# The last two steps of the first FFN: gates, ups, then four steps' downs; decays and output-matrix preparation moved

## The chip, the cores and the metric

The kernel runs as one launch on all eight NeuronCores of one Trainium2 chip, every core with its own half row of the batch. The metric is the device time of the slowest core, in microseconds (us).

## The reference

The program is one macaron block on x of shape (4, 256, 256):

```
x = x + 0.5 * ffn(layernorm(x))
x = x + attn(layernorm(x))          # RWKV-like: token mix, r k v g, scan with decay, Wo, layernorm
x = x + 0.5 * ffn(layernorm(x))
```

The FFN adds 16 routed experts of width 176 (6 of 16 per token, picked by groups) and two shared ones. Each is a gated product: silu(h Wg) * (h Wu), times the token's weight for that expert, times the down matrix. In the attention, w = exp(-exp(time_decay)) is the decay of the scan, and the output is layernorm(o * g @ Wo) * ln_w + ln_b.

## The kernel before

A core holds 128 tokens of its own and the 128 ahead of them or, in the first half, stand-ins (OWN and PRE), 256 columns in the first FFN. All expert weights together are 25 tiles of 128 hidden units. Every fp32 product is made as three matmuls of a high and a low part (`three`, L1135 to L1138), so each weight piece is split into `w_hi` (ScalarE, L553) and `w_lo` (VectorE, L782).

The first FFN runs in 14 steps (`STEPS_1`). Most steps hold two tiles (512 columns); steps 12 and 13, the last two, hold one tile each (256 columns). A step s goes through the engines so:

- TensorE: `gate_up(s, GATE)` into PSUM bank G[s % 2], `gate_up(s, UP)` into U[s % 2] (6 matmuls each for one tile, 12 for two).
- ScalarE: `silu(s)` from G to `sil` (L561).
- GpSimd: `scale(s)` times the token's expert weight (L427).
- VectorE: `product(s)` with U into bank T[s % 2] (L803).
- ScalarE: `it_high(s)` rounds T into `it_hi`, slot s % 2 of two (L578); it waits until the down of step s - 2 has read the slot.
- VectorE: `it_low(s)` makes the rest, `it_lo` (L833).
- TensorE: `down(s)` adds into Y[OWN] and Y[PRE] (6 matmuls for one tile, 12 for two).

Each engine runs its instructions in the order in which the code writes them, and waits by semaphores. TensorE's order at the end of the first FFN is gates 12, ups 12, down 10, gates 13, ups 13, down 11, down 12, down 13 (L1365 to L1370). ScalarE's is silu 13, `it_high(12)`, the load of the Exp table (`load_table(1)`, L506), `it_high(13)`, `decays` (three small activations, L580 to L586), the load of the Sqrt table (L642 to L652). `decays` waits for `decay_cut` 2, which GpSimd gives after `scale(13)` and one instruction on `power_t` (L433 to L436).

VectorE's order is in L986 to L999: the `prep_norm` calls take mean and variance of rows that the final layernorm needs (ln_b and the two halves of `wo`), `piece_low` splits weights. Then `add_ffn` adds Y to x, the attention's norm follows, and TensorE turns the tokens (L1147). `keep_clock` (L1253) issues matmuls that nothing reads.

`prep_weights` (L935) makes `neg_wo`, `neg_x` and the output matrix times ln_w in two halves (`wz`, L943) and its mean (`neg_wz`, L947). It stands after `v_low` and ahead of the scan's first `outer(0)` (L1080 to L1084). The scan works by batches: TensorE spreads v (`spread_v`), VectorE multiplies (`outer`, L1029) and scans (L1037), GpSimd multiplies by r.

Of the kernel before, what the change touches and what calls it, by code (L numbers as in the profile page):

```python
# [21 lines left out]
F32 = mybir.dt.float32  # L22
F32R = mybir.dt.float32r
ALU = mybir.AluOpType
# [3 lines left out]
P = 128  # L28
CORES = 8
BATCH, SEQ, C = 4, 256, 256  # L30
K = C // P
# [26 lines left out]
STEPS_1 = len(PAIRS)  # L58
# [74 lines left out]
def macaron(nc, x_d, w_d, aw_d, c_d, decay_rows_d, times_d, out_d):  # L133
    ctx = ExitStack()
    with ctx:
# [37 lines left out]
        at = [0]  # L173
# [124 lines left out]
        def half(bank, i):  # L298
            return bank[:, i * C:(i + 1) * C]
# [53 lines left out]
        def scaled_before(s):  # L353
            return sum(routed(q) for q in range(LATE[0] + 1, s))

        def inter_of(s):

            if s < STEPS_1:
                return T[s % 2][:, 0:width(s)]
            return inter[:, s % NR, 0:width(s)]  # L360
# [7 lines left out]
        def wait_all_split(engine):  # L368
            engine.wait_ge(lo_done, PIECES)
# [130 lines left out]
        def _(act):  # L500
# [3 lines left out]
            def load_table(n, function):  # L504

                nc.scalar.activation(warm[:, n:n + 1], eps[:], function)  # L506
# [60 lines left out]
            def it_high(s):  # L567
                if s == LATE[0]:
                    act.wait_ge(first_scaled, 1)
                elif s < STEPS_1:  # L570
                    act.wait_ge(inter_done, s + 1)
                else:
                    act.wait_ge(turned, s - STEPS_1 + 1)
                if s >= TR:
                    act.wait_ge(down_done, s - TR + 1)
                n = width(s)
                src = T[s % 2][:, 0:n]
                nc.scalar.copy(it_hi[:, s % TR, 0:n], src).then_inc(it_hi_done, 1)  # L578

            def decays():  # L580

                act.wait_ge(decay_cut, 2)
                nc.scalar.activation(lam[:], lam[:], ACT.Exp).then_inc(lam_done, 1)
                act.wait_ge(lam_done, 1)
                nc.scalar.activation(lam_neg[:], lam[:], ACT.Copy, scale=-1.0).then_inc(lam_done, 1)
                nc.scalar.activation(decay[:], lam[:], ACT.Exp, scale=-1.0).then_inc(decay_done, 1)  # L586
# [54 lines left out]

            for s in range(6, STEPS_1):  # L642
                silu(s)
                it_high(s - 1)
                for i in pieces_in(s):
                    piece_high(i)
                if SPREAD_AT <= s < SPREAD_AT + 3:
                    spread_matrices(s - SPREAD_AT)
            load_table(1, ACT.Exp)
            it_high(STEPS_1 - 1)  # L650
            decays()
            load_table(2, ACT.Sqrt)  # L652


# [75 lines left out]
        def _(dve):  # L730
# [45 lines left out]
            def piece_low(i):  # L776
                _, n = piece_at(i)
                if i:
                    dve.wait_ge(hi_done, i)
                else:  # L780
                    dve.wait_ge(first_hi_done, 1)
                nc.vector.tensor_tensor(piece(w_lo, i), raw[:, i % RAW, 0:n], piece(w_hi, i).bitcast(F32),  # L782
                                        ALU.subtract).then_inc(lo_done, 1)
# [43 lines left out]
            def it_low(s):  # L827
                dve.wait_ge(it_hi_done, s + 1)
                if s >= TR:
                    dve.wait_ge(down_done, s - TR + 1)  # L830
                n = width(s)
                src = T[s % 2][:, 0:n]
                nc.vector.tensor_tensor(it_lo[:, s % TR, 0:n], src, it_hi[:, s % TR, 0:n].bitcast(F32),  # L833
                                        ALU.subtract).then_inc(it_lo_done, 1)

            def route(again, early, grouped, midway, later):
# [92 lines left out]
            def prep_norm(n, src):  # L929

                nc.vector.bn_stats(prep_stats[:, n, :], src).then_inc(prep_stat, 1)
                dve.wait_ge(prep_stat, n + 1)
                nc.vector.bn_aggr(prep_mv[:, n, :], prep_stats[:, n, :]).then_inc(prep_mean, 1)

            def prep_weights():  # L935

                dve.wait_ge(prep_mean, 1 + K)
                nc.vector.tensor_scalar(neg_wo[:], prep_mv[:, 1:, 0], -1.0, None, ALU.mult).then_inc(wo_mean, 1)
                dve.wait_ge(ln_mv, N_A0 + 1)
                nc.vector.scalar_tensor_tensor(out=neg_x[:], in0=prep_mv[:, 0, 0:1], scalar=-1.0, in1=mv[:, N_A0 % 2, 0:1],  # L940
                                               op0=ALU.mult, op1=ALU.subtract).then_inc(x_mean, 1)
                for k in range(K):
                    nc.vector.scalar_tensor_tensor(out=wz[:, k, :], in0=wo[:, k, :], scalar=prep_mv[:, 1 + k, 0:1],  # L943
                                                   in1=ln_w, op0=ALU.subtract, op1=ALU.mult,
                                                   accum_out=wz_total[:, k:k + 1]).then_inc(wz_made, 1)
                dve.wait_ge(wz_made, K)
                nc.vector.tensor_scalar(neg_wz[:], wz_total[:], -1.0 / C, None, ALU.mult).then_inc(wz_mean, 1)  # L947

# [34 lines left out]
            piece_low(9)  # L983
            it_low(4)
            piece_low(10)
            for s in range(6, STEPS_1):  # L986
                if s < STEPS_1 - 1:
                    product(s)
                else:
                    dve.wait_ge(c_loaded, 16)  # L990
                    prep_norm(0, ln_b)
                it_low(s - 1)
                for i in pieces_in(s):
                    piece_low(i)
            product(STEPS_1 - 1)
            dve.wait_ge(aw_loaded, 16)
            prep_norm(1, wo[:, 0, :])
            it_low(STEPS_1 - 1)
            prep_norm(2, wo[:, 1, :])  # L999

# [5 lines left out]
            for t in (OWN, PRE):  # L1006
                dve.wait_ge(cb_turned, 1)
                norm_scale(N_A0 + t, x[:, t, :], h[:, t, :], ln_h)

            wait_all_split(dve)  # L1010
            dve.wait_ge(ha_done, 1)
            dve.wait_ge(ha_pre, 1)
# [12 lines left out]
            def outer(b):  # L1025

                dve.wait_ge(vb_done, b + 1)
                bank = values_of(b).rearrange("p (u k t) -> p u k t", u=UB, k=K)
                nc.vector.tensor_tensor(bank, all_units(ks[:, :, 0:P]), bank, ALU.mult).then_inc(kv_done, 1)  # L1029

            def scan(b, first, units):

                dve.wait_ge(kv_done, b + 1)
                if b >= 2:
                    dve.wait_ge(rs_done, b - 1)
                part, cols = slice(first * K, (first + units) * K), slice(first * K * P, (first + units) * K * P)
                nc.vector.tensor_tensor_scan(  # L1037
                    state[:, b % 2, part].rearrange("p u t -> p (u t)"),
                    decay_t[:, part].rearrange("p u t -> p (u t)"),
                    values_of(b)[:, cols], 0.0, ALU.mult, ALU.add).then_inc(scan_done, 1)  # L1040
# [37 lines left out]
            dve.wait_ge(pads_set, 3)  # L1078

            v_low()  # L1080
            prep_weights()
            dve.wait_ge(dt_done, K)
            dve.wait_ge(k_out, 1)
            outer(0)  # L1084
            scan(0, 0, UB)
            outer(1)
            for b in range(1, SPLIT_AT):
                outer(b + 1)
# [45 lines left out]
        def _(pe):  # L1134
# [91 lines left out]
            def down(s):  # L1226
                pe.wait_ge(it_lo_done, s + 1)
                if s < STEPS_1:
                    tiles, at, passes = PAIRS[s], SEQ, 2
                else:  # L1230
                    tiles, at, passes = range(FIRST[s - STEPS_1], FIRST[s - STEPS_1 + 1]), P, 1
                    if s == STEPS_1:

                        pe.wait_ge(og_done, 1)
                for n, tile in enumerate(tiles):
                    c = chunk_of(tile)
                    wait_split(pe, piece_of(c, DOWN))
                    off = piece_at(piece_of(c, DOWN))[0] + (tile - FIRST[c]) * C
                    cols = slice(off, off + C)
                    order = (PRE, OWN) if s == STEPS_1 - 1 else range(passes)  # L1240
                    for t in order:
                        rows = slice(n * at + t * P, n * at + (t + 1) * P)
                        mm = three(half(Y[t], 0), it_hi[:, s % TR, rows], it_lo[:, s % TR, rows],
                                   w_hi[:, cols], w_lo[:, cols], n == 0 and s in (0, STEPS_1),
                                   tile == TILES - 1)
                        if s == STEPS_1 - 1 and t == PRE:
                            mm.then_inc(pre_down_done, 1)
                mm.then_inc(down_done, 1)
# [113 lines left out]
                gate_up(s, UP)  # L1362
            down(2)
            down(3)
            for s in range(6, STEPS_1):  # L1365
                gate_up(s, GATE)
                gate_up(s, UP)
                down(s - 2)
            down(STEPS_1 - 2)
            down(STEPS_1 - 1)  # L1370


            keep_clock(G[1], ident, WARM_NORM)
# [139 lines left out]
```

## Time and profile before

| | us |
|---|---|
| median of three runs | 127.47 (127.44 to 127.8) |
| the profiled execution's own time | 127.42 |
| its span, slowest core (core 5) | 125.3 |
| spans of the eight cores | 123.9 to 125.3 |

The profile is of the slowest core. The span runs from its first to its last instruction; 2.12 us of the execution's own time lie around it. TensorE is busy in 93% of the span, though ends of matmuls are modelled. Positions in time are from the span's start. A timeline row gives start, duration, engine, line, operation, out<-in, shape and count, and in brackets the idle time ahead of it with what ended it.

### The profile page before, as it was taken

Reading aid. Unit: us, or ns where it says so; the run is one execution under the profiler, and the core shown is the slowest. Engines: PE = TensorE matmul, PEld = TensorE weight load, DVE = VectorE, ACT = ScalarE, POOL = GpSimd, SP = SyncE. Lnnn points to the kernel's source line nnn. Section 1 sums busy time; section 2 is a strip of 40 time slices with the busy share of each in tenths; the row PEclk is TensorE's granted clock in tenths of the full one; section 3 lists DMA queues with packets and bytes.
Section 4 is the critical chain, followed back from the end, with each engine's and each line's share of the span. In section 5 each row is a group of like instructions: output and inputs, shape, how many; then the busy total and the mean of one; then the engine's idle time right before and its main releaser. Section 6 shows DMA issues by size and latency. Waiting matters only on the chain.

```text
span 125.3 us, 2365 instructions; the slowest of 8 cores (123.9 to 125.3 us)
## 1 busy us (share of the span) xinstructions
PE 116.8 (93%) x860; PEld 106.4 (85%) x860; DVE 85.5 (68%) x180; ACT 66.6 (53%) x124; POOL 44.5 (36%) x54
## 2 busy tenths in 40 slices
PE   5999999999999999998998996998899999999991
PEld 5889899999899999998987895675589888898990
DVE  0667899869786696658886999999377762440451
ACT  4466882596744864684675789805045323232320
POOL 4010000472516433444597367979000043033200
PEclk9999999999999999999999999999999999999999
DMA  3999997764688327992000000000000000000001
GB/s 90 198 256 265 318 326 191 186 173 160 165 285 240 103 59 203 260 347 98 5 0 0 0 0 5 3 0 3 0 0 0 5 0 0 0 0 0 5 0 42
DMA packets 4187, 12.50 MB, mean 100 GB/s; under 512 B 592, under 2 KB 1232, under 8 KB 4048
## 3 DMA queue, kind: packets, MB, share of 16 engines
q1 hardware_dynamic: 3888, 12.19, 33.8%
q10 hardware_dynamic: 288, 0.16, 0.4%
q8 instruction: 7, 0.11, 0.4%
q14 instruction: 4, 0.03, 0.1%
HBM read 12.22 MB, written 0.13 MB: 99 GB/s over the span
## 4 chain that ended last, share of the span: by engine, by line
PE 33%; issue 19%; DVE 15%; POOL 14%; DMA 8%; ACT 7%; SPq 1%; POOLq 0%; DVEq 0%
POOL sil L427 12%; DMA raw<-in_w 8%; PE G L1201 5%; PE U L1201 5%; PE Y L1136 4%; PE Y L1138 3%; PE Y L1137 3%; DVE w_lo L782 3%; PE G L1205 2%; PE U L1205 2%; DVE raw L1037 2%; PE T L1217 2%; ACT L506 2%; DVE turned_sb L833 2%; DVE stats L743 1%
## 5 line engine op out<-in xcount | busy, mean ns | idle before, releaser
L427 POOL TENSOR_TENSOR sil<-sil,cb 128x512 f32<-128x512 f32 (+1 forms) x11 | 16.6, 1517 | 37.2 <-ACT sil L561 22.2
L782 DVE TENSOR_TENSOR w_lo<-raw,w_hi 128x1024 fp32r<-128x1024 f32 (+2 forms) x21 | 22.9, 1102 | 0.9 <-ACT w_hi L553 0.8
L1136 PE MATMUL Y<-w_hi,turned_sb 128*128 128x256 f32 x75 | 21.9, 291 | 0.9 <-DVE w_lo L782 0.4
L1137 PE MATMUL Y<-w_hi,turned_sb 128*128 128x256 f32 x75 | 20.9, 279 | 0.0
L1138 PE MATMUL Y<-w_lo,turned_sb 128*128 128x256 f32 x75 | 20.9, 278 | 0.0
L553 ACT CAST w_hi<-raw 128x1024 fp32r<-128x1024 f32 (+2 forms) x20 | 19.1, 973 | 2.8 <-DMA raw<-in_w 2.8
L578 ACT CAST turned_sb<-T 128x512 fp32r<-128x512 f32 (+2 forms) x21 | 11.3, 539 | 10.5 <-PE T L1217 8.3
L1136 PEld LDWEIGHTS Y<-w_hi,turned_sb 128*128 128x128 f32 x75 | 14.1, 188 | 1.9 <-DVE turned_sb L833 1.0
L803 DVE TENSOR_TENSOR T<-sil,U 128x512 f32<-128x512 f32 (+1 forms) x14 | 8.9, 637 | 10.0 <-POOL sil L427 9.8
L427 POOL TENSOR_TENSOR sil<-sil,comb 128x512 f32<-128x512 f32 (+1 forms) x5 | 5.4, 1076 | 25.9 <-ACT sil L564 25.9
L561 ACT ACTIVATE sil<-G 128x512 f32<-128x512 f32 (+1 forms) x14 | 7.8, 555 | 12.7 <-PE G L1138 12.6
L833 DVE TENSOR_TENSOR turned_sb<-T,turned_sb 128x512 fp32r<-128x512 f32 (+2 forms) x21 | 13.2, 628 | 1.9 <-ACT turned_sb L578 1.8
L1136 PE MATMUL U<-h_hi,w_hi 128*128 128x256 f32 x50 | 14.2, 283 | 0.3 <-DVE w_lo L782 0.3
L1137 PEld LDWEIGHTS Y<-w_hi,turned_sb 128*128 128x128 f32 x75 | 14.1, 188 | 0.0
L1138 PEld LDWEIGHTS Y<-w_lo,turned_sb 128*128 128x128 f32 x75 | 14.1, 188 | 0.0
L1138 PE MATMUL U<-h_lo,w_hi 128*128 128x256 f32 x50 | 13.9, 278 | 0.0
L1137 PE MATMUL U<-h_hi,w_lo 128*128 128x256 f32 x50 | 13.9, 278 | 0.0
L806 DVE SCALAR_TENSOR_TENSOR raw<-U,rstd,sil 128x512 f32<-128x512 f32 (+2 forms) x7 | 4.9, 694 | 12.2 <-POOL sil L427 11.4
L1136 PE MATMUL G<-h_hi,w_hi 128*128 128x256 f32 x44 | 12.4, 282 | 0.0
L1138 PE MATMUL G<-h_lo,w_hi 128*128 128x256 f32 x44 | 12.2, 278 | 0.0
L1137 PE MATMUL G<-h_hi,w_lo 128*128 128x256 f32 x44 | 12.2, 278 | 0.0
L1136 PEld LDWEIGHTS U<-h_hi,w_hi 128*128 128x128 f32 x50 | 9.4, 187 | 0.6 <-issue 0.4
(203 smaller groups left out, 271.6 us busy)
## 6 DMA issues: line engine op xcount, KB each, us to landing
raw<-in_w SPq DMA_DIRECT2D x15, 512.0 KB, 5.1
aw<-in_aw SPq DMA_DIRECT2D x1, 1280.0 KB, 10.0
raw<-in_w SPq DMA_DIRECT2D x3, 384.0 KB, 7.1
raw<-in_w SPq DMA_DIRECT2D x3, 256.0 KB, 3.7
cst<-in_consts SPq DMA_DIRECT2D x1, 514.5 KB, 6.8
x<-in_x ACTq DMA_DIRECT2D x1, 128.0 KB, 3.4
x<-in_x SPq DMA_DIRECT2D x1, 128.0 KB, 3.2
power_t<-in_decay_rows SPq DMA_DIRECT2D x1, 128.0 KB, 6.7
```

The lines of the kernel that those rows point to most:

```text
L427: nc.gpsimd.tensor_tensor(by, by, weight, ALU.mult).then_inc(scaled_done, 1)
L553: nc.scalar.copy(piece(w_hi, i), raw[:, i % RAW, 0:n]).then_inc(hi_done, 1)
L561: nc.scalar.activation(sil[:, s % SR, 0:n], G[s % 2][:, 0:n], ACT.Silu).then_inc(sil_done, 1)
L578: nc.scalar.copy(it_hi[:, s % TR, 0:n], src).then_inc(it_hi_done, 1)
L782: nc.vector.tensor_tensor(piece(w_lo, i), raw[:, i % RAW, 0:n], piece(w_hi, i).bitcast(F32), ALU.subtract).then_inc(lo_done, 1)
L803: nc.vector.tensor_tensor(inter_of(s), sil[:, s % SR, 0:n], U[s % 2][:, 0:n], ALU.mult).then_inc(inter_done, 1)
L833: nc.vector.tensor_tensor(it_lo[:, s % TR, 0:n], src, it_hi[:, s % TR, 0:n].bitcast(F32), ALU.subtract).then_inc(it_lo_done, 1)
L1136: nc.tensor.matmul(out, m_h, w_h, start=first, stop=False)
L1137: nc.tensor.matmul(out, m_l, w_h, start=False, stop=False)
L1138: return nc.tensor.matmul(out, m_h, w_l, start=False, stop=last)
L1201: nc.tensor.matmul(out, h_hi[:, k, 0:P], columns(part, c, gu)[:, k, :], start=(k == 0 and part is w_hi), stop=False)
L1205: mm = nc.tensor.matmul(out, h_lo[:, k, 0:P], columns(w_hi, c, gu)[:, k, :], start=False, stop=(k == K - 1))
```

## The change

TensorE makes the gates of steps 12 and 13, then both steps' ups, then the downs of steps 10 to 13 in a row. The products of steps 12 and 13 lie side by side in slot 0 of `it_hi` and `it_lo` (`turned_at`: step 13 at column 256), so both wait for down 10 alone. ScalarE makes silu 13 directly after piece 20's high part, then loads Exp, runs `decays`, and only then `it_high(12)` and `it_high(13)`. VectorE makes `it_low(11)` and `piece_low(20)` ahead of `product(12)` and `product(13)`. Of `prep_weights`, the negated means and the first half of `wz` come after the attention's norm and ahead of the wait for the turned tokens; the second half stays after `v_low`; the mean of `wz` comes after the first scan.

```diff
+        def turned_at(s):
+            if s == STEPS_1 - 1:
+                return (s - 1) % TR, width(s - 1)
+            return s % TR, 0
...
                 if s >= TR:
-                    act.wait_ge(down_done, s - TR + 1)
+                    act.wait_ge(down_done, (s - 1 if s == STEPS_1 - 1 else s) - TR + 1)
...
-                nc.scalar.copy(it_hi[:, s % TR, 0:n], src).then_inc(it_hi_done, 1)
+                nc.scalar.copy(it_hi[:, slot, at:at + n], src).then_inc(it_hi_done, 1)
...
                 silu(s)
-                it_high(s - 1)
+                if s < STEPS_1 - 1:
+                    it_high(s - 1)
...
             load_table(1, ACT.Exp)
+            decays()
+            it_high(STEPS_1 - 2)
             it_high(STEPS_1 - 1)
-            decays()
             load_table(2, ACT.Sqrt)
...
-            for s in range(6, STEPS_1):
-                if s < STEPS_1 - 1:
+            for s in range(6, STEPS_1 - 1):
+                if s < STEPS_1 - 2:
                     product(s)
-                else:
-                    dve.wait_ge(c_loaded, 16)
-                    prep_norm(0, ln_b)
                 it_low(s - 1)
                 for i in pieces_in(s):
                     piece_low(i)
+            dve.wait_ge(c_loaded, 16)
+            prep_norm(0, ln_b)
+            product(STEPS_1 - 2)
             product(STEPS_1 - 1)
             dve.wait_ge(aw_loaded, 16)
             prep_norm(1, wo[:, 0, :])
+            it_low(STEPS_1 - 2)
             it_low(STEPS_1 - 1)
             prep_norm(2, wo[:, 1, :])
...
+            prep_weights()
             wait_all_split(dve)
             dve.wait_ge(ha_done, 1)
...
             v_low()
-            prep_weights()
+            scale_output(1)
             dve.wait_ge(dt_done, K)
             dve.wait_ge(k_out, 1)
             outer(0)
             scan(0, 0, UB)
+            output_mean()
             outer(1)
...
-            for s in range(6, STEPS_1):
+            for s in range(6, STEPS_1 - 2):
                 gate_up(s, GATE)
                 gate_up(s, UP)
                 down(s - 2)
-            down(STEPS_1 - 2)
-            down(STEPS_1 - 1)
+            for gu in (GATE, UP):
+                for s in (STEPS_1 - 2, STEPS_1 - 1):
+                    gate_up(s, gu)
+            for s in range(STEPS_1 - 4, STEPS_1):
+                down(s)
```

`prep_weights` now makes `neg_wo`, `neg_x` and `scale_output(0)`; `scale_output(k)` is the instruction of L943 for one half, and `output_mean` is L946 and L947.

## Rows read from the trace of the kernel before

**Rows 1.** The page: busy us, share of the span and instructions of each engine.

```profile
PE 116.8 (93%) x860; PEld 106.4 (85%) x860; DVE 85.5 (68%) x180; ACT 66.6 (53%) x124; POOL 44.5 (36%) x54
```

**Rows 2.** Busy time in one stretch: length, then PE, PEld, DVE, ACT, POOL, clock, DMA.

```profile
56.13:64.30 8.17, 7.49 (x63) 7.11 (x61) 6.45 (x16) 5.14 (x12) 4.63 (x6) 1.00 0.12 48
```

**Rows 3.** The chain of waits, 56 to 66 us: start, length, what.

```profile
61.13 1.28 ACT L506
```

**Rows 4.** Timeline of TensorE, steps 12 and 13 and their downs.

```profile
56.13 0.28 PE L1136 MATMUL G<-h_hi,w_hi 128*128 128x256 f32 x1
...
57.43 0.28 PE L1138 MATMUL U<-h_lo,w_hi 128*128 128x256 f32 x1
58.12 0.36 PE L1136 MATMUL Y<-w_hi,turned_sb 128*128 128x256 f32 x1 [0.41 <-DVE w_lo L782]
...
62.24 0.28 PE L1138 MATMUL Y<-w_lo,turned_sb 128*128 128x256 f32 x1
...
62.95 0.28 PE L1138 MATMUL Y<-w_lo,turned_sb 128*128 128x256 f32 x1
63.50 0.39 PE L1136 MATMUL Y<-w_hi,turned_sb 128*128 128x256 f32 x1 [0.27 <-DVE turned_sb L833]
63.72 0.28 PE L1137 MATMUL Y<-w_hi,turned_sb 128*128 128x256 f32 x1
...
64.30 2.17 PE L1253 MATMUL G<-ident 128*128 128x128 f32 x18
```

**Rows 5.** Timeline of ScalarE, same stretch.

```profile
57.79 0.63 ACT L553 CAST w_hi<-raw 128x512 fp32r<-128x512 f32 x1
60.46 0.38 ACT L561 ACTIVATE sil<-G 128x256 f32<-128x256 f32 x1 [2.04 <-PE G L1138]
...
62.61 0.37 ACT L578 CAST turned_sb<-T 128x256 fp32r<-128x256 f32 x1
62.88 0.21 ACT L583 ACTIVATE lam<-lam 128x2 f32<-128x2 f32 x1
...
63.23 0.19 ACT L586 ACTIVATE decay<-lam 128x2 f32<-128x2 f32 x1
```

**Rows 6.** Timeline of GpSimd, same stretch.

```profile
57.51 1.06 POOL L427 TENSOR_TENSOR sil<-sil,cb 128x256 f32<-128x256 f32 x1 [1.98 <-ACT sil L561]
...
60.93 0.74 POOL L427 TENSOR_TENSOR sil<-sil,cb 128x256 f32<-128x256 f32 x1 [2.17 <-ACT sil L561]
61.63 0.85 POOL L436 TENSOR_SCALAR power_t<-power_t 128x256 f32<-128x256 f32 x1
```

**Rows 7.** Timeline of VectorE, same stretch.

```profile
56.77 1.21 DVE L782 TENSOR_TENSOR w_lo<-raw,w_hi 128x1024 fp32r<-128x1024 f32 x1
...
58.94 0.68 DVE L833 TENSOR_TENSOR turned_sb<-T,turned_sb 128x512 fp32r<-128x512 f32 x1
59.54 0.68 DVE L782 TENSOR_TENSOR w_lo<-raw,w_hi 128x512 fp32r<-128x512 f32 x1
...
64.15 0.77 DVE L925 SCALAR_TENSOR_TENSOR x<-Y,x 128x256 f32<-128x256 f32 x2 [0.16 <-PE Y L1138]
```

**Rows 8.** All instructions of GpSimd's line L427: shortest, median, longest in ns.

```profile
L427 POOL TENSOR_TENSOR sil<-sil,cb x11: 736/1437/2009, 22.7 to 60.9; 128x512 f32<-128x512 f32 x9, 128x256 f32<-128x256 f32 x2
```

**Rows 9.** Timeline of VectorE from the turned tokens into the scan.

```profile
68.28 0.43 DVE L1013 TENSOR_TENSOR raw<-raw 128x256 f32<-128x256 f32 x1 [1.04 <-ACT raw L662]
...
70.72 0.16 DVE L938 TENSOR_SCALAR neg_wo<-prep_mv 128x2 f32<-128x2 f32 x1
...
71.26 0.48 DVE L943 SCALAR_TENSOR_TENSOR sil<-aw,prep_mv,cst 128x256 f32<-128x256 f32 x1
...
71.89 0.70 DVE L1029 TENSOR_TENSOR G<-raw,G 128x512 f32<-128x512 f32 x1
...
78.45 0.70 DVE L1029 TENSOR_TENSOR G<-raw,G 128x512 f32<-128x512 f32 x1 [0.18 <-PE G L1295]
```

**Rows 10.** Timeline of TensorE: the last matmul of the first spread of v.

```profile
71.38 0.28 PE L1295 MATMUL G<-v_lo,spread_sb 128*128 128x256 f32 x1
```

More of the change, by code:

```diff
@@ L574, in it_high @@
                 if s >= TR:
-                    act.wait_ge(down_done, s - TR + 1)
+                    act.wait_ge(down_done, (s - 1 if s == STEPS_1 - 1 else s) - TR + 1)
+                slot, at = turned_at(s)
                 n = width(s)
                 src = T[s % 2][:, 0:n]
-                nc.scalar.copy(it_hi[:, s % TR, 0:n], src).then_inc(it_hi_done, 1)
+                nc.scalar.copy(it_hi[:, slot, at:at + n], src).then_inc(it_hi_done, 1)
             def decays():
@@ L829, in it_low @@
                 if s >= TR:
-                    dve.wait_ge(down_done, s - TR + 1)
+                    dve.wait_ge(down_done, (s - 1 if s == STEPS_1 - 1 else s) - TR + 1)
+                slot, at = turned_at(s)
                 n = width(s)
                 src = T[s % 2][:, 0:n]
-                nc.vector.tensor_tensor(it_lo[:, s % TR, 0:n], src, it_hi[:, s % TR, 0:n].bitcast(F32),
+                nc.vector.tensor_tensor(it_lo[:, slot, at:at + n], src, it_hi[:, slot, at:at + n].bitcast(F32),
                                         ALU.subtract).then_inc(it_lo_done, 1)
@@ L941, in prep_weights, with scale_output, output_mean @@
                                                op0=ALU.mult, op1=ALU.subtract).then_inc(x_mean, 1)
[L942 to L945, printed above, removed]
+                scale_output(0)
+            def scale_output(k):
+                nc.vector.scalar_tensor_tensor(out=wz[:, k, :], in0=wo[:, k, :], scalar=prep_mv[:, 1 + k, 0:1],
+                                               in1=ln_w, op0=ALU.subtract, op1=ALU.mult,
+                                               accum_out=wz_total[:, k:k + 1]).then_inc(wz_made, 1)
+            def output_mean():
                 dve.wait_ge(wz_made, K)
@@ L1240, in down @@
                     order = (PRE, OWN) if s == STEPS_1 - 1 else range(passes)
+                    slot, first = turned_at(s)
                     for t in order:
-                        rows = slice(n * at + t * P, n * at + (t + 1) * P)
-                        mm = three(half(Y[t], 0), it_hi[:, s % TR, rows], it_lo[:, s % TR, rows],
+                        rows = slice(first + n * at + t * P, first + n * at + (t + 1) * P)
+                        mm = three(half(Y[t], 0), it_hi[:, slot, rows], it_lo[:, slot, rows],
                                    w_hi[:, cols], w_lo[:, cols], n == 0 and s in (0, STEPS_1),
```

## The prediction

> **What bounds the kernel now.** The page comes first: TensorE is busy in 93% of the span [rows 1], so an edit gains where TensorE stands still, or where the chain leaves it. Next the stretch that the change reorders, from step 12's first gate to the first matmul of `keep_clock`: 8.17 us, of which 7.49 busy, at a granted clock of 1.00 [rows 2]. The timeline of TensorE shows two holes in it [rows 4]. The last up of step 12 starts at 57.43 and down 10 only at 58.12: it needs the low part of weight piece 19, which VectorE ends at 56.77 + 1.21 = 57.98 [rows 7]. Down 12 issues its last matmul at 62.95 and down 13 starts at 63.50. The chain of waits says why: the Exp table load stands in it [rows 3], and behind it `it_high(13)` and `it_low(13)`. `it_high(13)` couldn't start much before 62.61 without the load either: it waits for down 11 to free its slot, whose last matmul ends at 62.24 + 0.28 = 62.52 [rows 4, 5]. From down 13 on the chain goes through `add_ffn` at 64.15 into the norm, so what is gained here should reach the end; no transfer of weights is left behind it (DMA share 0.12 in this stretch) [rows 2].
>
> **TensorE's new order.** The matmuls stay 60: 24 of gates and ups, 12 for each of downs 10 and 11, 6 for each of downs 12 and 13. Their spacing is (57.43 - 56.13) / 11 = 0.118 us and (62.95 - 62.24) / 6 = 0.118, elsewhere a little less: I take 0.117. After a wait the second follows 63.72 - 63.50 = 0.22 after the first, 0.10 more [rows 4]. The two holes cost 58.12 - 57.55 = 0.57 and 63.50 - 63.07 = 0.43, with two restarts some 1.15 to 1.2. In the new order the 24 gates and ups take 56.13 to 58.94, so piece 19 (57.98) is ready for down 10. Down 10 ends its issue at 60.34, down 11 at 61.75. Both downs have their operands early: steps 10 and 11's products don't move, and `it_low(11)` comes directly after piece 19's low part, about 57.95 to 58.6, by 0.68 us [rows 7]. Without any wait `keep_clock` would start at 61.75 + 12 x 0.117 = 63.15, 1.15 before 64.30.
>
> **Does step 12 reach down 12 by 61.75?** This decides the size, and it hangs on a queue: ScalarE now has `decays` ahead of `it_high(12)`, and `decays` waits for GpSimd's `scale(13)` and its cut of `power_t`.
>
> - Gate 13 is ready at about 57.8. ScalarE is then at piece 20's high part (57.79, 0.63), so silu 13 runs at 58.3 to 58.7 by its 0.38 [rows 5]. The Exp load and its first use then take 1.3 + 0.2, to about 60.15 (the 1.28 of [rows 3]), ahead of GpSimd, so they cost nothing.
> - GpSimd starts `scale(13)` at 58.77. This size took 0.74 once and 1.06 once [rows 6]. The longer one ran beside `w_lo` work of VectorE (56.77 to 57.98); here `piece_low(20)` would run at about 58.5 to 59.2, as `it_low(11)` stands ahead of it [rows 7]. I take 1.0, with ends 0.74 and, if it must sit out the whole 0.68 as well, 1.42. The cut follows with 0.85. So `decay_cut` 2 comes at about 60.6 (ends 60.3 and 61.0).
> - `decays` needs from 62.88 to 63.23 + 0.19, with overlap 0.5 [rows 5]: `it_high(12)` starts at 60.66 + 0.5 = 61.16. Down 10, which frees the slot, is done at 60.34 + 0.16 = 60.5 and is no longer the limit.
> - From `it_high` to the first matmul of its down it was 63.50 - 62.61 = 0.89 [rows 4, 5]. Down 12 starts at 62.05, 0.30 late. `it_high(13)` and `it_low(13)` follow by 0.28 and 0.4, done at 62.3, inside down 12's 0.8 us: down 13 doesn't wait.
>
> `keep_clock` then starts at 62.05 + 0.22 + 11 x 0.117 = 63.56 instead of 64.30: **0.74 us gained**. `prep_norm(2)` ends at about 62.9, ahead of `add_ffn` at about 63.4. Sqrt's load runs from about 61.8 to 63.3, and the norm's root is not wanted before 64.9.
>
> The Trainium skill (page SBUF — State Buffer, section "Who interferes with whom") says that a VectorE instruction with two SBUF inputs contends with a GpSimd instruction that reads SBUF, and that the later one is blocked for the other's whole length. `piece_low` reads `raw` and `w_hi`, both in SBUF, and 1.06 against 0.74 us in [rows 6] agrees in kind, though the longer row lost 0.32 of the 0.47 us that a full block would give. By full blocking `scale(13)` would end 0.1 later than I take it and the gain would be 0.64. It is the rule that speaks against putting `piece_low(20)` beside `scale(13)`.
>
> **The output matrix.** VectorE stands idle for 1.04 us ahead of L1013, waiting for ScalarE's copy of the turned tokens [rows 9]. What moves there took 71.26 - 70.72 = 0.54 us, two tiny instructions and a half of `wz` [rows 9]. It costs 0 as long as that hole stands, and 0.54 without it. The hole ends where ScalarE's copies end, which this edit doesn't touch. Later, `outer(0)` started at 71.89 behind all of `prep_weights` [rows 9]; now only one half stands before it, but its operand comes from the first spread of v, done at 71.38 + 0.28 = 71.66 [rows 10]. It gains 71.89 - 71.70 = 0.19; the mean of `wz`, now behind the first scan, gives back what it took before, 71.89 less the end of the second half's issue at about 71.78, so 0.11. What is left, 0.08, is lost at 78.45, where VectorE waits for TensorE's spread [rows 9], whose own order hangs on the r projection and ScalarE and doesn't move by this edit. I take 0, with ends of 0.1 gained and 0.1 lost.
>
> **Sum.** Against the profiled execution: 127.42 - 0.74 = 126.68. The median of the runs shown is 0.05 above it, so the forecast is 126.7. The new slots and waits issue no instruction of their own. Less than 0.3%, 0.38 us, can't be told from no change.
>
> **The rivals.**
>
> - *The forecast with a late down 12* (gain 0.5 to 1.0, 126.7), 0.60.
> - *No wait at all before down 12*: GpSimd runs `scale(13)` in 0.74 and ScalarE follows tighter. For it: the undisturbed row [rows 6]; against: even then `it_high(12)` is at 60.87 and down 12 at 61.76, on the edge. 127.42 - 1.15 = 126.27, with the scan's 0.1 126.2. 0.17.
> - *GpSimd sits out all of piece 20's split.* `scale(13)` takes 1.42, down 12 starts 0.42 later, gain 0.32: 127.1, about the border of what can be told. For it: 1.06 against 0.74 [rows 6]. Against: only 0.32 was lost there. 0.13.
> - *The change doesn't do what it says*: one hole is closed, yet a wait further on takes it (the start of the attention or the scan is held by something that didn't move). Gain 0 to 0.2, 127.35. Against: POOL's mixing of v, the nearest such thing, starts after the cut of `power_t` and so goes forward too. 0.05.
> - *Slower*: GpSimd's two instructions become the road to down 12. The point from which it decides is a cut that ends after 60.6 + 0.74 = 61.34. The line's longest instruction is 2.01 us, with twice the columns [rows 8]; if `scale(13)` took that and the cut lost the 0.32 us that the disturbed row of [rows 6] lost, the cut would end at 58.77 + 2.01 + 1.17 = 61.95, 0.61 past the point: 127.42 + 0.61 = 128.0. For it: ScalarE keeps its order and can't pass `decays`; against: both rows of this size are at 1.06 or below. 0.05.
>
> Faster by over 0.3%: 0.60 + 0.17 and 0.05 of the third case, 0.82; within 0.3%: its other 0.08 and the 0.05 of the fourth, 0.13; slower by over 0.3%: 0.05. The range that leaves two in ten out is 126.2 to 127.1.
>
> **What would show it.** After: no hole before down 10; down 12's first matmul at about 62.05 with some 0.3 us of wait on `it_low`, released by ScalarE's cast right behind `decays`; none before down 13; `keep_clock` at 63.56; `scale(13)` near 1.0; the hole before L1013 down from 1.04 to about 0.45; `outer(0)` 0.74 + 0.19 = 0.93 before its 71.89, but the `outer` of 78.45 only 0.74 before. I am wrong in size if `scale(13)` is not near 1.0, and in kind if `keep_clock` comes no earlier, or if it does and the end of the span doesn't follow.

## The result: 1.03 us faster in the medians, 0.76 us in the traces

The changed kernel took 126.44 us (median of 6 runs, 126.17 to 126.67) against 127.47 before (6 runs, 127.18 to 127.8): a ratio of 0.9917, 95% interval 0.9896 to 0.9937. The forecast of 126.7 was a gain of 0.77. The profiled execution itself went from 127.42 to 126.67, by 0.75.

The slowest core's end depends also on when its tokens and first weights arrive: the eight cores reach VectorE's low part of piece 19 up to 1.5 us apart in either kernel. So I read the change from fixed points inside each core: from the start of that low part (same order of work ahead of it in both kernels) to the end. That is 68.5 to 68.66 us on the eight cores before and 67.75 to 67.84 after. The gain inside is 0.76 us; the interval of the ratio is 0.80 to 1.33 us, just above it. The same kernel timed once more (after_again, below) gave 0.9930 (0.9909 to 0.9951), 0.62 to 1.16 us, which holds it. So whole times show that the kernel is faster; how much each part gives is read from the stretches.

First the page's busy times of the changed kernel, beside [rows 1], and then the busy times of the stretch that answers to [rows 2]: TensorE's idle time in it goes from 8.17 - 7.49 = 0.68 to 7.53 - 7.21 = 0.32 us.

```profile
PE 116.2 (93%) x860; PEld 106.0 (85%) x860; DVE 85.2 (68%) x180; ACT 66.3 (53%) x124; POOL 45.4 (36%) x54
```

```profile
56.13:63.66 7.53, 7.21 (x63) 7.01 (x62) 6.24 (x16) 5.67 (x13) 6.08 (x7) 1.00 0.16 65
```

Its timeline of TensorE, beside [rows 4]. By chance this slowest core reaches the first gate of step 12 at 56.13 too, so positions compare directly. Down 10 starts at 58.96 with nothing ahead of it. One hole is left, ahead of down 12, and `keep_clock` starts at 63.66 instead of 64.30.

```profile
56.13 0.28 PE L1155 MATMUL G<-h_hi,w_hi 128*128 128x256 f32 x1
...
58.96 0.28 PE L1155 MATMUL Y<-w_hi,turned_sb 128*128 128x256 f32 x1
...
61.58 0.28 PE L1157 MATMUL Y<-w_lo,turned_sb 128*128 128x256 f32 x1
62.17 0.39 PE L1155 MATMUL Y<-w_hi,turned_sb 128*128 128x256 f32 x1 [0.32 <-DVE turned_sb L843]
```

The chain of waits of the changed kernel (start, length, what), where [rows 3] had the Exp load: it now runs through GpSimd, whose last step releases `decays` on ScalarE.

```profile
58.58 0.70 POOL lam L438
59.28 0.73 POOL sil L433
60.01 0.83 POOL power_t L442
...
60.87 0.21 ACT lam L590
...
61.40 0.27 ACT turned_sb L585
...
61.70 0.43 DVE turned_sb L843
...
62.17 0.39 PE Y L1155
```

GpSimd's timeline, beside [rows 6], and two lines of VectorE's, beside [rows 7]. Between the two products GpSimd cuts `lam`, the two columns of `time_decay` (a cut is the minimum with a constant). Before, that took 0.21 us:

```profile
58.55 0.21 POOL L432 TENSOR_SCALAR lam<-cst 128x2 f32<-128x2 f32 x1
```

Here it takes 0.75: it starts in the same moment as piece 20's low part on VectorE. `scale(13)` stands behind it, starts at 59.27 and then takes the undisturbed 0.74.

```profile
57.50 1.08 POOL L433 TENSOR_TENSOR sil<-sil,cb 128x256 f32<-128x256 f32 x1 [1.98 <-ACT sil L567]
58.55 0.75 POOL L438 TENSOR_SCALAR lam<-cst 128x2 f32<-128x2 f32 x1
59.27 0.74 POOL L433 TENSOR_TENSOR sil<-sil,cb 128x256 f32<-128x256 f32 x1
59.98 0.86 POOL L442 TENSOR_SCALAR power_t<-power_t 128x256 f32<-128x256 f32 x1
```

```profile
58.55 0.68 DVE L791 TENSOR_TENSOR w_lo<-raw,w_hi 128x512 fp32r<-128x512 f32 x1
...
61.70 0.76 DVE L843 TENSOR_TENSOR turned_sb<-T,turned_sb 128x256 fp32r<-128x256 f32 x2 [0.68 <-ACT turned_sb L585]
```

VectorE from the turned tokens into the scan, beside [rows 9]. The hole ahead of the token subtraction shrinks from 1.04 to 0.50 us; the moved half of the preparation stands in the rest. The first `outer` now waits for the spread of v, 0.60 us, and the mean of `wz` stands behind the scan.

```profile
67.57 0.43 DVE L1031 TENSOR_TENSOR raw<-raw 128x256 f32<-128x256 f32 x1 [0.50 <-ACT raw L671]
...
71.08 0.70 DVE L1047 TENSOR_TENSOR G<-raw,G 128x512 f32<-128x512 f32 x1 [0.60 <-PE G L1315]
...
72.95 0.14 DVE L963 TENSOR_SCALAR neg_wz<-wz_total 128x2 f32<-128x2 f32 x1
...
77.73 0.70 DVE L1047 TENSOR_TENSOR G<-raw,G 128x512 f32<-128x512 f32 x1 [0.17 <-PE G L1315]
```

**The stretches of every kernel run**, each the difference of two timeline positions, median of the eight cores. W is the start of piece 19's low part, K the first matmul of `keep_clock`, S the token subtraction, O the first `outer`, Z the product of the sums with g_t.

| kernel | W to K | K to S | S to O | O to Z | W to end |
|---|---|---|---|---|---|
| before | 7.54 | 3.98 | 3.61 | 16.89 | 68.53 |
| after | 6.90 | 3.91 | 3.51 | 16.97 | 67.77 |
| seam_only | 6.90 | 3.91 | 3.60 | 16.89 | 67.81 |
| prep_only | 7.59 | 4.00 | 3.52 | 16.98 | 68.60 |
| cut_one | 6.31 | 3.99 | 3.51 | 16.98 | 67.33 |
| decays_last | 6.32 | 4.00 | 3.52 | 16.98 | 67.34 |
| lam_early | 6.71 | 3.91 | 3.51 | 16.98 | 67.65 |
| split20_late | 6.41 | 3.91 | 3.52 | 16.97 | 67.31 |
| gate_up_pairs | 6.90 | 3.91 | 3.51 | 16.98 | 67.78 |
| slots_before | 6.90 | 3.92 | 3.51 | 16.97 | 67.81 |
| slots_decays_last | 6.87 | 3.91 | 3.51 | 16.98 | 67.80 |
| best | 6.30 | 3.91 | 3.51 | 16.98 | 67.25 |
| after_again | 6.91 | 3.91 | 3.51 | 16.98 | 67.81 |
| best_again | 6.29 | 3.91 | 3.51 | 16.98 | 67.19 |

Cores of one run agree within 0.25 us in the last column, but for two cores of prep_only. I take differences of 0.1 and more from it as real. On the chip of seam_only, prep_only, cut_one and decays_last (before: 127.85 us in the median there) and on that of lam_early, split20_late, gate_up_pairs and best (before: 127.78) one half had a granted clock of 0.95 to 0.98, and the slow runs are left out of the times and ratios below. So whole times are compared with before on the same chip, and the stretches carry the argument. Of the versions lam_early, split20_late, gate_up_pairs, slots_before and slots_decays_last, timed once each, only the stretches are read.

### The profile page after: what moved, and what is told of

Same layout as the page of the kernel before. It is cut to its first block, busy times and chain, and to the rows that moved or that the text cites. A ratio compares the mean times of both kernels' runs of the same rounds, so it can differ in the third digit from the quotient of the medians.

```text
span 124.6 us, 2365 instructions; the slowest of 8 cores (123.1 to 124.6 us)
## 1 busy us (share of the span) xinstructions
PE 116.2 (93%) x860; PEld 106.0 (85%) x860; DVE 85.2 (68%) x180; ACT 66.3 (53%) x124; POOL 45.4 (36%) x54
## 4 chain that ended last, share of the span: by engine, by line
PE 32%; issue 20%; POOL 17%; DVE 14%; DMA 7%; ACT 6%; SPq 1%; POOLq 0%; DVEq 0%; ACTq 0%
POOL sil L433 13%; DMA raw<-in_w 7%; PE G L1220 5%; PE U L1220 5%; PE Y L1155 3%; PE Y L1157 3%; PE Y L1156 3%; PE G L1224 2%; PE U L1224 2%; DVE raw L1055 2%; PE T L1236 2%; DVE w_lo L791 2%; DVE stats L752 1%; PE U L1273 1%; PE Y L1330 1%
```

## The experiments

### The two halves of the change

seam_only puts the preparation back:

```diff
-            prep_weights()
             wait_all_split(dve)
...
             v_low()
+            prep_weights()
             scale_output(1)
+            output_mean()
...
             scan(0, 0, UB)
-            output_mean()
```

> The changed kernel with prep_weights back in one block behind v_low; the reorder of the last steps stays. Theory A (the reorder carries the gain, the move of the output matrix is worth nothing at the end): from the start of piece 19's low part to keep_clock 6.9 us as in the changed kernel (7.54 before), from L1013's counterpart to the first outer 3.6 us again instead of 3.51, and from the first outer to the last product with g_t 16.89 instead of 16.97; piece 19 to the end 67.8 us (67.77 changed, 68.53 before). Time 126.4 to 126.5. Rival B (the move brings a part that the reorder can't): piece 19 to the end 67.95 or more, time 126.65 or more.

Measured: 127.08 us (median of 9 runs), ratio to before 0.9941 (0.9905 to 0.9978), W to end 67.81. Theory A stands by the stretches: all of the gain is there without the move. The time is 0.6 us above the 126.4 to 126.5 expected, which alone would fit rival B; but before was 0.4 us higher on this chip too, and rival B's 67.95 or more from W to end did not come.

prep_only makes that move in the kernel before and nothing else:

```diff
+            prep_weights()
             wait_all_split(dve)
...
             v_low()
-            prep_weights()
+            scale_output(1)
...
             scan(0, 0, UB)
+            output_mean()
```

> The kernel before with the move of the output matrix alone. Theory A: keep_clock 7.54 us behind the start of piece 19's low part, first outer 0.1 us earlier behind the token subtraction, given back by the mean of wz and by the wait for the spread of v: to the end 68.5 us, time 127.4 to 127.5. Rival B: to the end 68.3 or less, time 127.25 or less. Rival C (the half of wz meets GpSimd's decay_t multiplication, which here still runs at 67.3, and waits for it): the hole before the token subtraction is gone and that subtraction starts 0.1 or more later, time 127.6.

Measured: 127.86 us (median of 8 runs), ratio 1.0025 (0.9983 to 1.0066), above the 127.4 to 127.5 expected as before itself was there; W to end 68.60; two cores at a granted clock of 0.955 were at 69.33. S to O is 0.09 shorter and O to Z 0.09 longer: what the first `outer` gains is given back in the scan, as expected. Rivals B and C find nothing: the hole ahead of the subtraction is still 0.50 us wide there.

### What holds down 12

cut_one lets `decays` wait for the cut of `lam` alone:

```diff
             def decays():
-                act.wait_ge(decay_cut, 2)
+                act.wait_ge(decay_cut, 1)
...
             def token_powers():
+                act.wait_ge(decay_cut, 2)
```

> The changed kernel, but decays waits only for the cut of lam (2 columns), and token_powers waits for the cut of power_t. Theory A (GpSimd's queue of lam, scale 13 and power_t, held up by VectorE's piece 20, sets down 12's start): decays starts at about 60.2, where the Exp table is loaded, it_high(12) at about 60.65, down 12 no longer waits; keep_clock comes 0.45 to 0.55 us earlier (6.4 us behind piece 19's start), piece 19 to the end 67.3, time 125.9 to 126.0. Rival D (ScalarE's table load or down 10 sets it anyway): down 12 starts less than 0.2 earlier, time 126.3 or more.

Measured: 126.59 us (median of 5 runs, 126.52 to 127.99), above the 125.9 to 126.0 expected; ratio 0.9937 (0.9895 to 0.9978), which does not part it from seam_only's 0.9941. The stretches do: W to K 6.31, 0.59 less than after, no hole left on TensorE, W to end 67.33. Rival D falls: neither the Exp load nor down 10 held down 12, GpSimd's queue did. The timeline of ScalarE shows `decays` right behind the Exp load's first use, with no idle time (core 5):

```profile
57.31 1.28 ACT L512 ACT_TABLE_LOAD   x1
58.61 0.20 ACT L512 ACTIVATE warm<-eps 128x1 f32<-128x1 f32 x1
58.72 0.19 ACT L590 ACTIVATE lam<-lam 128x2 f32<-128x2 f32 x1
...
59.18 0.65 ACT L585 CAST turned_sb<-T 128x256 fp32r<-128x256 f32 x2
```

Of the 0.59 us at K 0.44 reach the end. 0.08 are lost between K and S, the other 0.07 are within the scatter. In that stretch the normalisation of the first tokens takes 0.53 us instead of 0.41, beside the second of GpSimd's two `decay_t` multiplications, which starts 0.10 ahead of it (same kernel and core, VectorE, then GpSimd):

```profile
63.59 0.53 DVE L773 TENSOR_SCALAR h<-x,mv,rstd 128x256 f32<-128x256 f32 x1
```

```profile
63.49 0.93 POOL L456 TENSOR_SCALAR decay_t<-decay_t,decay 128x256 f32<-128x256 f32 x1
```

To run side by side is not enough for it. In split20_late, below, the same normalisation lies wholly beside the same multiplication, which started 0.30 ahead, and takes 0.41 (core 1, VectorE, then GpSimd):

```profile
63.83 0.41 DVE L772 TENSOR_SCALAR h<-x,mv,rstd 128x256 f32<-128x256 f32 x1
```

```profile
63.53 0.96 POOL L456 TENSOR_SCALAR decay_t<-decay_t,decay 128x256 f32<-128x256 f32 x1
```

Over the eight cores of all runs it is longer, 0.45 to 0.54 us, where one of the two multiplications starts inside it or up to 0.16 us ahead; where the last start is 0.25 us or more ahead it takes 0.41 to 0.45, and on nearly every core 0.41 or 0.42. Why the start counts is not shown.

decays_last puts `decays` behind both casts, as it stood in the kernel before.

```diff
             load_table(1, ACT.Exp)
-            decays()
             it_high(STEPS_1 - 2)
             it_high(STEPS_1 - 1)
+            decays()
```

> The changed kernel with decays behind it_high(13), as in the kernel before; everything else stays. Theory A: it_high(12) at about 60.55, when down 10 is done, down 12 without a wait, keep_clock 0.45 to 0.55 earlier as in cut_one, piece 19 to the end 67.3, time 125.9 to 126.0: decays between is then the one part of the change that costs. Rival D: no difference, time 126.3 or more. Rival E (decays late makes GpSimd's decay_t and so the first scan late): keep_clock earlier but the first outer not, time 126.2 or more.

Measured: 126.71 and 126.77 us, ratio 0.9933 (0.9909 to 0.9957), above the 125.9 to 126.0 expected; W to K 6.32, W to end 67.34. Theory A stands by the stretches, E falls (S to O is unchanged). So `decays` between, one named part of the change, cost 0.58 us at K and 0.43 at the end.

### Who holds GpSimd, and how long

lam_early makes GpSimd's cut of `lam` ahead of `scale(12)`:

```diff
-            for s in range(LATE[0] + 1, STEPS_1 - 1):
+            for s in range(LATE[0] + 1, STEPS_1 - 2):
                 scale(s)
             pool.wait_ge(c_loaded, 16)
             nc.gpsimd.tensor_scalar(lam[:], ...).then_inc(decay_cut, 1)
+            scale(STEPS_1 - 2)
             scale(STEPS_1 - 1)
```

> The changed kernel with the cut of lam ahead of GpSimd's scale(12), so that it no longer stands between piece 20's low part and scale(13). Theory A1 (whoever comes second is held for the whole of the first's instruction): the cut of lam takes 0.21 us, but scale(13), ready 0.2 us into piece 20's low part, is held itself until that ends, so it ends at the same time, 3.25 us behind the start of piece 19's low part, and keep_clock stays at 6.9. Rival A2 (only the small cut was held, a wide product loses part of its speed): scale(13) ends 0.2 to 0.3 earlier, keep_clock at 6.6 to 6.7.

Measured: one run, 126.93 us; W to K 6.71, W to end 67.65. GpSimd, then VectorE, of core 1:

```profile
58.42 1.04 POOL L433 TENSOR_TENSOR sil<-sil,cb 128x256 f32<-128x256 f32 x1 [0.19 <-ACT sil L568]
```

```profile
58.19 0.68 DVE L792 TENSOR_TENSOR w_lo<-raw,w_hi 128x512 fp32r<-128x512 f32 x1
```

`scale(13)` takes 1.04 us, 0.30 over its 0.74, and ends 3.04 behind W. A1 had it at 3.25 and no gain; the 0.2 gained is A2's number, but not A2's reason: the product loses nearly all of the overlap, as does the small cut. Three cases of before, after and this kernel say so. The overlap with VectorE's low part is 57.98 - 57.51 = 0.47, 59.23 - 58.55 = 0.68 and 58.87 - 58.42 = 0.45; the excess over the undisturbed length is 1.06 - 0.74 = 0.32, 0.75 - 0.21 = 0.54 and 0.30. Each time GpSimd loses the overlap less 0.14 or 0.15 us, whatever its own size. It is no matter of three rows: in the traces of all runs, on all cores, 738 of these products (256 and 512 columns) and cuts of `lam` start with or inside one low part of VectorE and overlap it by over 0.2 us, and each loses the overlap less 0.12 to 0.16. Where the overlap is 0.15 or less, they lose at most 0.02.

One core of cut_one and one of best show the same without an edit. On core 4 of cut_one the cut of `lam` starts 0.04 us ahead of piece 20's low part instead of with it, and takes 0.21; the next in the queue, `scale(13)`, is then the one held, with 1.04 as in lam_early (GpSimd, then VectorE):

```profile
57.99 0.21 POOL L438 TENSOR_SCALAR lam<-cst 128x2 f32<-128x2 f32 x1
58.27 1.04 POOL L433 TENSOR_TENSOR sil<-sil,cb 128x256 f32<-128x256 f32 x1
```

```profile
58.03 0.68 DVE L792 TENSOR_TENSOR w_lo<-raw,w_hi 128x512 fp32r<-128x512 f32 x1
```

GpSimd is through `scale(13)` 3.12 us behind W there, 0.13 us earlier than on the other cores. The small cut in the way costs that much, the rest is the low part's.

split20_late puts piece 20's low part behind the two products on VectorE:

```diff
                 it_low(s - 1)
-                for i in pieces_in(s):
-                    piece_low(i)
+                if s < STEPS_1 - 2:
+                    for i in pieces_in(s):
+                        piece_low(i)
...
             product(STEPS_1 - 1)
+            for i in pieces_in(STEPS_1 - 2):
+                piece_low(i)
```

> The changed kernel with piece 20's low part behind products 12 and 13 on VectorE. Theory A: without it beside them the cut of lam takes 0.21 and scale(13) starts 2.0 us behind piece 19's start (2.51 changed) and takes 0.74; GpSimd then reaches the cut of power_t first and VectorE's piece 20 is held behind it until about 3.55, so that it takes 1.0 or more instead of 0.68. decays starts at 3.6 instead of 4.1. it_high(12) comes 0.45 earlier, but it_low(12) stands behind piece 20 and the statistics on VectorE: keep_clock at 6.6 to 6.9. Rival (the lock has nothing to do with the 0.75 us of the cut of lam): the cut still takes over 0.5 us.

Measured: one run, 126.61 us; W to K 6.41, W to end 67.31. GpSimd, then VectorE, core 1:

```profile
57.23 0.22 POOL L438 TENSOR_SCALAR lam<-cst 128x2 f32<-128x2 f32 x1
57.47 0.74 POOL L433 TENSOR_TENSOR sil<-sil,cb 128x256 f32<-128x256 f32 x1
58.18 0.86 POOL L442 TENSOR_SCALAR power_t<-power_t 128x256 f32<-128x256 f32 x1
```

```profile
58.58 0.68 DVE L791 TENSOR_TENSOR w_lo<-raw,w_hi 128x512 fp32r<-128x512 f32 x1
```

The first half holds: with no low part beside it, the cut of `lam` takes 0.22 and `scale(13)` starts 2.03 behind W. The second half misses: piece 20's low part starts 0.4 us into GpSimd's cut of `power_t` and still takes 0.68, and the cut keeps its 0.86. So the one that came second was not held this time, and that on all eight cores alike, and K comes at 6.41, better than the 6.6 to 6.9 expected.

VectorE can be held, though, by another sort of GpSimd instruction. In every kernel of this case GpSimd's own token subtraction, a `tensor_tensor`, still runs when VectorE starts the first of four equal `scalar_tensor_tensor` (token mixes, two inputs in SBUF). From before, core 5, GpSimd, then VectorE:

```profile
68.36 0.81 POOL L456 TENSOR_TENSOR raw<-raw 128x256 f32<-128x256 f32 x1 [0.81 <-ACT raw L663]
```

```profile
68.74 0.58 DVE L1021 SCALAR_TENSOR_TENSOR raw<-raw,cst 128x128 f32<-128x128 f32 x1
```

With 0.43 us of overlap this first one takes 0.58 or 0.59 us on all cores of all runs, the other three 0.33 to 0.35. So the order of start alone doesn't tell who waits; the GpSimd instruction that VectorE didn't wait for was a `tensor_scalar`, with one tensor to read. That this is what parts the two cases is not tested.

### Which parts of the new order matter

gate_up_pairs has TensorE make gates 12, ups 12, gates 13, ups 13.

```diff
-            for gu in (GATE, UP):
-                for s in (STEPS_1 - 2, STEPS_1 - 1):
+            for s in (STEPS_1 - 2, STEPS_1 - 1):
+                for gu in (GATE, UP):
                     gate_up(s, gu)
```

> The changed kernel with gates 12, ups 12, gates 13, ups 13 on TensorE instead of both gates first. Silu 13 then comes some 0.65 us later, at 2.3 us behind piece 19's start. Theory A (GpSimd is free for scale(13) only at 2.5, as the cut of lam is held by piece 20): keep_clock at 6.9, no change or up to 0.1 later, so gates first is worth nothing in this version. Rival F (silu 13's time passes on to down 12): keep_clock at 7.3 or more, down 12's hole 0.4 or more wider.

Measured: one run, 126.7 us; W to K 6.90, the same as after. Silu 13 came less than 0.2 us later, as ScalarE was busy with piece 20 till then anyway (1.69 behind W instead of 1.55), so my 0.65 was too large. K does not move, and GpSimd took `scale(13)` up at the same 2.51 behind W, but with so small a delay the run can't test F: what a silu 13 0.65 us later would do stays open.

slots_before gives step 13 slot 1 again, so that its cast waits for down 11.

```diff
-            if s == STEPS_1 - 1:
-                return (s - 1) % TR, width(s - 1)
             return s % TR, 0
...
-                    act.wait_ge(down_done, (s - 1 if s == STEPS_1 - 1 else s) - TR + 1)
+                    act.wait_ge(down_done, s - TR + 1)
```

> The changed kernel with step 13's product in slot 1 again, so that it_high(13) waits for down 11 (done 5.1 us behind piece 19's start) and not for down 10. Theory A (GpSimd's queue sets down 12, and down 12's six matmuls cover the rest): it_high(13) starts 0.3 later, its down at 6.0 would be ready before down 12 has ended its issue at 6.1 to 6.2: keep_clock stays at 6.9, so the shared slot is worth nothing in this version. Rival: down 13 waits and keep_clock comes at 7.1 or later.

Measured: one run, 127.07 us; W to K 6.90, W to end 67.81. `it_high(13)` starts 0.39 us later, 5.18 behind W instead of 4.79, and down 12 covers it. The shared slot is worth nothing in the changed kernel.

slots_decays_last is both undone, slots and `decays`.

> decays_last with the slots of the kernel before. Theory A: down 12 starts without a wait, but it_high(13) can start only when down 11 is done, at 5.1, its down follows 0.89 later at 6.0 with a hole of 0.5, and keep_clock comes at 6.8 instead of 6.3: the shared slot is worth 0.5 us once down 12 no longer waits. Rival: keep_clock at 6.3 to 6.4, the slot is worth nothing.

Measured: one run, 126.75 us; W to K 6.87, against 6.32 with the shared slot. The hole moves to down 13 (TensorE, core 1, then ScalarE's two casts):

```profile
62.02 0.38 PE L1153 MATMUL Y<-w_hi,turned_sb 128*128 128x256 f32 x1 [0.30 <-DVE turned_sb L841]
```

```profile
59.78 0.37 ACT L583 CAST turned_sb<-T 128x256 fp32r<-128x256 f32 x1 [0.37 <-PE Y L1155]
61.14 0.37 ACT L583 CAST turned_sb<-T 128x256 fp32r<-128x256 f32 x1 [0.99 <-PE Y L1155]
```

So with neither the shared slot nor `decays` between, the kernel is as good as the changed one (6.87 and 6.90). The slot opens 0.55 us that `decays` between then takes. What is left, TensorE's downs behind all gates and ups with silu 13 and the low parts moved forward, makes 7.54 - 6.87 = 0.67 us at K; it was not taken apart further. That it comes from the closed hole before down 10 and from steps 12 and 13 being ready earlier is read from the timelines, not shown by a run of its own.

### A version that beats both

best is cut_one, with GpSimd's cut of `power_t` moved from ahead of the v mix to just ahead of the scan.

```diff
             def decays():
-                act.wait_ge(decay_cut, 2)
+                act.wait_ge(decay_cut, 1)
...
             scale(STEPS_1 - 1)
-            pool.wait_ge(rows_loaded, 16)
-            nc.gpsimd.tensor_scalar(power_t[:], ...).then_inc(decay_cut, 1)
...
             nc.gpsimd.tensor_tensor(xm["v"][:, :, 0:P], ...).then_inc(xm_pre_done, 1)
+            pool.wait_ge(rows_loaded, 16)
+            nc.gpsimd.tensor_scalar(power_t[:], ...).then_inc(decay_cut, 1)
```

> cut_one (decays waits for lam's cut alone) with GpSimd's cut of power_t moved behind its add of the v mix, just ahead of the scan. Theory A: keep_clock at 6.3 us behind piece 19's start as in cut_one; GpSimd's decay_t multiplication runs 0.85 us earlier and is over when the first token normalisation runs, so that this takes 0.41 instead of 0.53 us and the token subtraction follows keep_clock at 3.91 instead of 4.0; piece 19 to the end 67.2 us, 1.3 less than before, ratio to before about 0.990. Rival G (that 0.1 is not GpSimd's doing): keep_clock to the token subtraction stays at 3.95 to 4.03. Rival H (the cut now holds the token powers or the scan): the last product with g_t comes 0.2 or more later behind the first outer than 16.97.

Measured: 126.53 us (median of 5 runs, 126.02 to 126.64), ratio 0.9893 (0.9862 to 0.9924); W to K 6.30, K to S 3.91 on all eight cores, O to Z 16.98, W to end 67.25. The first normalisation is back at 0.41 us, as both `decay_t` multiplications have started 0.87 us or more ahead of it. G and H fall.

The changed kernel and best once more, together on one chip:

> The changed kernel again, on the same chip as the next one. Ratio to before 0.991 to 0.995; piece 19 to the end 67.8 us.

> best again, beside the changed kernel. Theory A: piece 19 to the end 67.25 us, 0.5 less than the changed kernel, time 0.4 to 0.6 us below it and 1.2 to 1.5 below before, ratio 0.988 to 0.991.

Measured: the changed kernel 126.61 us (126.36 to 126.94), ratio to before 0.9930 (0.9909 to 0.9951); best 126.05 us (125.97 to 126.98), ratio 0.9900 (0.9875 to 0.9926). Both are faster than before. Between the two the intervals overlap, and so do the ranges through one run of best at 126.98, while its other five are below all six of the changed kernel; the medians differ by 0.56 us, and W to end by 0.62, with eight cores at 67.11 to 67.35 against eight at 67.73 to 67.95.

## Why the prediction came out, and where its steps missed

**TensorE's order: right.** Down 10 has no hole (58.96, forecast 58.94), down 11 ends its issue at 61.70 (forecast 61.75), down 13 doesn't wait. seam_only shows that the reorder alone carries the gain.

**GpSimd's part of the road to down 12: two terms wrong.** The step went from silu 13 straight to `scale(13)` at 58.77 and gave that 1.0 us. The cut of `lam`, which stands between in GpSimd's order, was not in the sum at all. It meets piece 20's low part, loses 0.54 us, and `scale(13)` starts at 59.27 with its full 0.74. The errors, 0.50 and -0.26, leave 0.24: `scale(13)` ended at 60.01 instead of 59.77. That they nearly cancel is luck; by the prediction's own sign (`scale(13)` not near 1.0) a size was wrong. The 1.0 was the right size for the case without that cut: lam_early measured 1.04. `decays` started at 60.87 instead of 60.66; the shorter road to the cast (0.44 instead of 0.5) and from the cast to down 12 (0.86 instead of 0.89) gave 0.09 of these 0.21 back. Down 12 started at 62.17 instead of 62.05, `keep_clock` at 63.66 instead of 63.56: 0.64 us gained there, not 0.74.

**Who is held, and for how long.** GpSimd's instructions behind a low part of VectorE lost the overlap less 0.12 to 0.16 us. VectorE's low part behind GpSimd's cut of `power_t` (split20_late) lost nothing, and VectorE's first token mix behind GpSimd's subtraction lost 0.24 of 0.43 us. The Trainium skill (page SBUF — State Buffer, section "Who interferes with whom") has the later one blocked for the whole of the other's instruction. The first of these agrees but for the 0.12 to 0.16, the second doesn't, the third does in part.

The prediction's own sums with a full block are off as well. It put the end of `scale(13)` 0.1 later than by its 1.0; from its low part, to 59.2, and 0.74 it is 59.94, 0.17 later than 59.77. And its rival with 1.42 adds all of the low part's 0.68, of which only 0.43 was left at 58.77.

**The way to the end: a term missed, a term right.** K to S got shorter by 0.07 us, which the prediction did not have. The first normalisation took 0.50 us before, where the second `decay_t` multiplication started inside it (66.56, the normalisation 66.23 to 66.73), and 0.41 after, where that start lies 0.68 ahead (64.91, the normalisation at 65.59). The prediction had no term for a collision that goes away. The preparation itself is 0 as forecast, with 0.09 to 0.10 gained at the first `outer` and 0.08 to 0.09 given back (forecast 0.19 and 0.11 with the wait for the spread taking the rest). The 0.19 was too large because the first `outer` started 0.13 us behind the end of the spread of v (70.95 to 71.08), where the prediction allowed 0.04. The fourth `outer` of the view, 78.45 before, is at 77.73: 0.72 earlier.

**The sum** of 0.74 against 0.76 from W to end is close because small errors cancel: 0.10 too much ahead of `keep_clock`, 0.07 too little up to the token subtraction, and some 0.05 behind it, which is within the scatter. That too is luck. The medians of whole runs say 1.03 and, in `after_again`, 0.87. The interval of the second holds 0.76, that of the first begins just above it, at 0.80; no stretch behind W has the rest, and its cause is open.

**The rivals.** No wait before down 12 (0.17) is what cut_one and decays_last made of the kernel: K 0.59 us earlier, where the sum had 1.15 - 0.74 = 0.41 for it and 0.10 for the error above; the rest is the spacing of the 60 matmuls, 0.1155 us there ((61.65 - 54.72) / 60) and not 0.117. GpSimd sitting out the whole of piece 20's split (0.13) is nearly what happened, by way of the small cut, but at a smaller price than the rival's: `scale(13)` ended at 60.01, 0.24 behind the forecast and not 0.42. The slower rival had the right place, the queue behind `decays`: its point was a cut of `power_t` that ends after 61.34, and it ended at 59.98 + 0.86 = 60.84, 0.50 earlier.

## What to carry to other kernels

When an activation that other work needs is put behind a wait, sum up the whole queue that gives that wait, tiny instructions included: here a cut of two columns took 0.54 us longer than alone, and the wait asked for a second cut that its reader didn't use. Closing one hole by a new slot and opening another by a new order can cancel exactly, so test the named parts of a change one by one, with the others in place and without. And read gains from fixed points inside each core; the ends of eight cores scattered by twice the effect.

## What the runs showed of the hardware that I had not expected

A GpSimd instruction of two columns took as long as VectorE's 128x512 subtraction of two SBUF operands beside it (0.75 against 0.68 us), where alone it takes 0.21. Behind these low parts of VectorE, GpSimd lost the overlap less 0.12 to 0.16 us in 738 cases from 2 to 512 columns. That size doesn't carry over to every pair: behind VectorE's own token subtraction of 128x256, also of two SBUF operands, with 0.35 us of overlap, GpSimd's took 0.81 or 0.82 us, where its next `tensor_tensor` of the same size took 0.73.

The other way round, a VectorE subtraction that started inside GpSimd's `tensor_scalar` (58.58 within 58.18 to 59.04) lost nothing, while a `scalar_tensor_tensor` of VectorE that started inside GpSimd's `tensor_tensor` took 0.58 instead of 0.34. And a VectorE `tensor_scalar` of 128x256 with two per-partition scalars took 0.45 to 0.54 us instead of 0.41 when a GpSimd `tensor_scalar` started inside it or just ahead, but 0.41 when it lay wholly beside one that had started 0.30 us earlier.
